# The dense rows of a perceptron layer as one fp32r matmul of 96 split rows, and no warming matmul ahead of the last features

## What was changed

The dense inputs and their weights come from the host three times, in rows 0 to 16, 32 to 48 and 64 to 80 of 96; the rest is zero. In the kernel ScalarE copies all 96 rows of each to fp32r (this rounds them), and VectorE then overwrites rows 32 to 63 of the inputs and rows 64 to 95 of the weights with what the rounding left (value minus rounded value). One fp32r matmul over the 96 rows thus adds high x high, low x high and high x low. It replaces the 17-row fp32 matmul in both lots. The matmul on other data ahead of the last features is dropped.

```diff
+DENSE_APART = 32
+DENSE = 3 * DENSE_APART
...
-        top1d_sb = parts["top1d"][0:D + 1, :]
+        top1d_sb = parts["top1d"][0:DENSE, :]
...
-        dense_sb = parts["dense"][0:D + 1, :]
+        dense_sb = parts["dense"][0:DENSE, :]
...
+        dense_split = nc.alloc_sbuf_tensor_at("dense_split", [DENSE, B], F32R, offset=mlp_at + 4 * used_x)
+        top1d_split = nc.alloc_sbuf_tensor_at("top1d_split", [DENSE, N1], F32R, offset=mlp_at + 4 * (used_x + B))
...
@@ VectorE, step
+                if edge == LAST_STEP - 1:
+                    for n, (split, whole) in enumerate(((dense_split, dense_sb), (top1d_split, top1d_sb))):
+                        rows = slice(DENSE_APART * (n + 1), DENSE_APART * (n + 2))
+                        dve.wait_ge(s_denseHigh, n + 1)
+                        nc.vector.tensor_tensor(split[rows, :], whole[rows, :], split[rows, :].bitcast(F32),
+                                                ALU.subtract).then_inc(s_denseLow, 1)
...
@@ ScalarE, step
+                if edge == LAST_STEP - 1:
+                    act.wait_ge(s_top, 16 * 6)
+                    nc.scalar.activation(dense_split[:, :], dense_sb, ACT.Copy).then_inc(s_denseHigh, 1)
+                    nc.scalar.activation(top1d_split[:, :], top1d_sb, ACT.Copy).then_inc(s_denseHigh, 1)
...
@@ TensorE, mlp1_first
+                pe.wait_ge(s_denseLow, 2)
...
-                    nc.tensor.matmul(total, top1d_sb[:, cols], dense_sb[:, rows],
+                    nc.tensor.matmul(total, top1d_split[:, cols], dense_split[:, rows],
                                      start=False, stop=True).then_inc(s_m1, 1)
...
@@ TensorE, mlp1_last
-                    nc.tensor.matmul(total, top1d_sb[:, cols], dense_sb[:, rows], start=False, stop=False)
-                keep_warm(WARM_LAST, rough_d[:, 0, :])
+                    nc.tensor.matmul(total, top1d_split[:, cols], dense_split[:, rows], start=False, stop=False)
...
@@ host
+    def three_times(v):
+        return np.tile(np.pad(v, ((0, DENSE_APART - len(v)), (0, 0))), (3, 1))
...
-        "dense": np.concatenate([a["dense_ctx"].T, np.ones((1, B), np.float32)]),
+        "dense": three_times(np.concatenate([a["dense_ctx"].T, np.ones((1, B), np.float32)])),
...
-        "top1d": np.concatenate([a["W_top1"][2 * P:], a["b_top1"][None]]),
+        "top1d": three_times(np.concatenate([a["W_top1"][2 * P:], a["b_top1"][None]])),
```

More of the change, by code:

```diff
@@ L167, in dlrm_tower @@
         x_rot = sb("x_rot", [P, SLOTS, T, C])
+        mlp_at = nc.sbuf_base - 4 * (SLOTS - MLP_AFTER % SLOTS) * T * C
         prod = sb("prod", [P, RING["P"], GT, C])
@@ L201, in dlrm_tower @@
         y_sb = parts["y"][0:1, :]
+        used_x = 2 * N1 + N1 + N1 // P * N2 + B + (N1 // P + N2 // P) * LOTS[0][1] + B
+        dense_split = nc.alloc_sbuf_tensor_at("dense_split", [DENSE, B], F32R, offset=mlp_at + 4 * used_x)
+        top1d_split = nc.alloc_sbuf_tensor_at("top1d_split", [DENSE, N1], F32R, offset=mlp_at + 4 * (used_x + B))
+        assert used_x + B + N1 <= T * C
         side = ctx.enter_context(nc.psum_tensor("side", [P, N1 // P, 512], F32))
@@ L236, in dlrm_tower @@
         s_feat = [sem("s_feat01"), sem("s_feat2")]
+        s_denseHigh = sem("s_denseHigh")
+        s_denseLow = sem("s_denseLow")
         s_m1 = sem("s_m1")
@@ L717, in layer @@
                     mm.then_inc(s_used[l], 1)
-            WARM_BEFORE, WARM_BETWEEN, WARM_LAST = 4, 4, 1
+            WARM_BEFORE, WARM_BETWEEN = 4, 4
             def keep_warm(n, unused):
```

## What the kernel has to compute

```python
e = jnp.stack([tbl_f[ids[:, f]] for f in range(32)], axis=1)     # 512 x 32 x 16
for i in range(3):                                               # x0 = h = e at first
    z = (x0[:, :, None, :] * h[:, None, :, :]).reshape(B, F * G, E)
    y = relu(einsum('oc,bce->boe', W[i], z) + b[i])              # 128 outputs
    x_keep, h = (y[:, :64], y[:, 64:]) if i != 2 else (y, y)
    xs.append(x_keep)
z = jnp.sum(jnp.concatenate(xs, axis=1), axis=2)                 # 512 x 256
h = jnp.concatenate([z, dense_ctx], axis=1)                      # 512 x 272
h = jnp.maximum(h @ W_top1 + b_top1, 0.0)                        # 512 outputs
h = jnp.maximum(h @ W_top2 + b_top2, 0.0)                        # 256 outputs
y = h @ W_top3
```

## Where the time went without the edit

| what | value |
|---|---|
| time, median of 3 (lowest to highest) | 527.06 us (525.26 to 529.51) |
| the profiled execution: time, span | 528.16 us, 526.2 us |
| mean granted TensorE clock over the span | 0.986 |
| busy: TensorE, VectorE, GpSimd, ScalarE | 93%, 83%, 75%, 52% |
| share of the chain that ended last: TensorE | 87% |
| 462.00 to 473.70 us (last chunk, layer 1): TensorE, VectorE, ScalarE busy | 11.70, 9.83, 3.73 us |
| 473.70 to 484.30 us (perceptron, first layer, first lot): TensorE, VectorE, ScalarE busy | 10.60, 2.96, 4.28 us |
| the same two stretches: granted clock | 1.00, 1.00 |
| 520.10 to 526.20 us: TensorE busy, granted clock | 3.31 us, 0.90 |

### One profiled run, no edit

One profiled execution on the slowest core, in us unless ns is written; L12 is line 12 of the kernel. 1 busy time (PEld: TensorE's weight loads), 2 busy tenths in 40 slices (PEclk: granted clock), 3 DMA queues, 4 the chain that ended last, 5 costly groups with the idle time before them and its releaser, 6 DMA issues.

```text
span 526.2 us, 5469 instructions
## 1 busy us (share of the span) xinstructions
PE 490.0 (93%) x1642; PEld 307.1 (58%) x1642; DVE 437.4 (83%) x405; ACT 273.5 (52%) x313; POOL 394.4 (75%) x260
## 2 busy tenths in 40 slices
PE   0568859999999999999999999999999999999997
PEld 0225535656565666667575657565666666574656
DVE  0374668999999999999999999999999999984650
ACT  2042346566565647474747565565647474734331
POOL 6889668788888889798889888888888474752440
PEclk9998969999999999999999999999999999999999
DMA  6668805546463717182735445463727080200000
GB/s 219 212 245 321 338 10 168 198 146 222 140 227 93 275 48 297 24 288 78 260 105 192 174 164 201 144 222 123 245 78 287 18 322 2 84 3 0 1 0 0
DMA packets 24054, 81.23 MB, mean 154 GB/s; under 512 B 4931, under 2 KB 16835, under 8 KB 19942
## 3 DMA queue, kind: packets, MB, share of 16 engines
q1 hardware_dynamic: 19942, 79.98, 42.0%
q0 software_dynamic: 4096, 1.06, 1.9%
HBM read 76.30 MB, written 4.72 MB: 154 GB/s over the span
## 4 chain that ended last, share of the span: by engine, by line
PE 87%; POOL 6%; DMA 3%; issue 2%; ACT 1%; DVE 0%; SPq 0%; DVEq 0%
PE y L704 16%; PE side L676 10%; PE side L704 10%; PE side L714 8%; PE side L716 8%; PE side L715 8%; PE y L714 7%; PE y L716 7%; PE y L715 7%; POOL emb L386 5%; PE side L680 2%; DMA x_still<-scratch 2%; PE side L777 2%; POOL low_S L396 1%; PE side L744 1%
## 5 line engine op out<-in xcount | busy, mean ns | idle before, releaser
L396 POOL TENSOR_TENSOR low_S<-rough,high_S 128x1024 fp32r<-128x1024 f32 x112 | 265.7, 2397 | 75.2 <-ACT high_S L587 75.0
L386 POOL DMA_INDIRECT emb<-in_tables,rows_sb x128 | 125.8, 983 | 36.8 <-issue 34.6
L587 ACT ACTIVATE high_S<-rough 128x1024 fp32r<-128x1024 f32 x112 | 118.5, 1058 | 52.7 <-DVE rough L474 51.6
L482 DVE TENSOR_TENSOR low_D<-rough_d,high_D 128x1024 fp32r<-128x1024 f32 x64 | 78.3, 1224 | 30.3 <-ACT high_D L587 29.8
L704 PE MATMUL y<-prod,wp_sb 128*128 128x512 f32 x200 | 94.1, 593 | 0.5 <-DVE prod L474 0.5
L474 DVE TENSOR_TENSOR rough<-x_rot,side 128x1024 f32<-128x1024 f32 x64 | 77.6, 1213 | 8.0 <-ACT side L556 8.0
L587 ACT ACTIVATE high_D<-rough_d 128x1024 fp32r<-128x1024 f32 x64 | 65.7, 1027 | 33.9 <-PE side L716 18.9
L714 PE MATMUL side<-high_S,w_high 128*128 128x512 f32 x120 | 59.5, 496 | 8.2 <-POOL low_S L396 8.2
L556 ACT ACTIVATE kept<-side,cb_sb 64x512 f32<-64x512 f32 x31 | 21.2, 683 | 86.8 <-PE side L716 86.4
L474 DVE TENSOR_TENSOR prod<-x_rot,h 128x1024 f32<-128x1024 f32 x48 | 58.4, 1216 | 1.8 <-PE side L704 1.8
L676 PE MATMUL side<-prod,w_sb 128*128 128x512 f32 x128 | 58.0, 594 | 1.6 <-DVE prod L454 1.6
(11 more groups left out here) (66 smaller groups left out, 651.5 us busy)
## 6 DMA issues: line engine op xcount, KB each, us to landing
x_rot<-scratch SPq DMA_DIRECT2D x15, 2560.0 KB, 9.1
x_rot<-scratch SPq DMA_DIRECT2D x15, 1536.0 KB, 6.2
x_still<-scratch SPq DMA_DIRECT2D x64, 64.0 KB, 3.5
scratch<-emb SPq DMA_DIRECT2D x16, 192.0 KB, 8.7
emb<-in_tables,rows_sb POOLq DMA_INDIRECT x128, 2.5
x_rot<-scratch SPq DMA_DIRECT2D x1, 2048.0 KB, 11.6
x_rot<-scratch SPq DMA_DIRECT2D x2, 768.0 KB, 6.2
x_rot<-in_w_split SPq DMA_DIRECT2D x1, 1408.0 KB, 8.7
```

The costliest lines, as they stand in the source:

```text
L386: nc.gpsimd.indirect_dma_start(out=emb[:, k, j, :], out_offset=None, in_=tables, in_offset=bass.IndirectOffsetOnAxis(ap=rows_sb[:, k, j:j ...
L396: nc.gpsimd.tensor_tensor(low["S"][:, at, :, :], rough[:, slot("rough S", k, layer, g), :, :], high["S"][:, at, :, :].bitcast(F32), ALU.su ...
L482: nc.vector.tensor_tensor(low["D"][:, at, :, :], rough_d[:, :, :], high["D"][:, at, :, :].bitcast(F32), ALU.subtract).then_inc(s_low["D"][ ...
L587: nc.scalar.activation(high[kind][:, slot(f"parts {kind}", k, layer, g), :, :], src, ACT.Copy).then_inc(s_high[layer], 1)
```

## Expected

The prediction took TensorE as the bound where the change acts: 3.7 us from the first lot plus 2.2 us from the last make 5.9 us, less about 0.3 us for a lower clock, giving 521.4 us, range 519.5 to 524.5.

## Timing with the edit

The kernel now needs 1.1% less time.

| what | before | after |
|---|---|---|
| time, median | 526.86 us (525.26 to 529.51) | 521.31 us (520.65 to 522.13) |
| ratio after / before, 95% interval | | 0.9891, 0.9865 to 0.9918 |
| span of the profiled execution | 526.2 us | 520.3 us |
| first lot's first layer, four output blocks | 10.57 us | 6.84 us |
| tail: from the last chunk's matmuls to the end of the last copy | 8.17 us | 6.35 us |

A forecast was written before the change was run, and what follows sets the result against it.

The forecast's parts named there:

- The likeliest case it named: Whole kernel: faster by over 1%, chance 0.57, against 0.38 within 1% and 0.05 slower.
- The main cause, as predicted: First lot's first layer, TensorE busy throughout: each output block saves 0.94 us, about 3.7 us for four.
- the prediction's guess that 96 rows behave like 128: First lot's first layer: 96 rows bring no short-row penalty, saving 0.94 us per output block, about 3.7 us for four.
- the case that the penalty of short rows stays: First lot's first layer: 96 rows still cost extra like 17 rows; the four blocks then save 3.0 us.
- The splitting cost nothing, as predicted: Two added operations each on ScalarE and VectorE, near 0.6 to 0.7 us each, counted as nothing, both engines being ahead.
- The fear that the larger weight loads come late: Loads some 10 us late delay the last chunk's low parts and starve TensorE: about 530 us; slower had chance 0.05.
- The prediction saved 2.2 us there: Last lot: last matmuls start at about 518.0 instead of 520.19, after the features at 517.88; 2.2 us saved.
- less 0.3 us for the clock: Very end of the kernel: a lower clock takes about 0.3 us off the gain.
- 1.2 us was predicted: Last lot: the four pairs of matmuls need about 1.2 us instead of 2.70 us, ending near 517.7.
- Of the 1.05 us almost all comes home: Last lot: dropping the 1.05 us warming matmul saves nearly its whole time; a little is lost waiting for features.
- a start 0.08 us earlier than forecast: Last lot: the last matmuls were forecast to start at about 518.0 instead of 520.19.
- The danger that the prediction named: Clock falls once the warming matmul is gone, costing 1 to 3 us and leaving the change near 523 us.

## Review

### Why the prediction was right

The forecast was 521.4 us in a range of 519.5 to 524.5 us, faster; the time is 521.31 us against 526.86 us. The likeliest case it named, faster by over 1%, holds for the median (1.1%), while the interval begins at 0.8%.

**The main cause, as predicted: TensorE time taken out of the first lot's first layer, where TensorE is the bound.** In the traces the layer fell from 10.57 to 6.84 us, so 3.73 us, and the prediction had 3.7 us. With the 96 split rows in the first lot alone, and the last lot as before, the kernel took 522.86 us against 526.29 us beside it: 3.43 of the 5.55 us.

**The 3.73 us have two sources, and the prediction's guess that 96 rows behave like 128 held.** About 2.2 us are the type: a dense matmul of 96 rows over 448 columns adds 0.75 us in fp32 and 0.20 us in fp32r. About 1.5 us are the row count: with the 17 rows merely padded to 96 by zeros, still in fp32, the layer took 9.03 us and the whole kernel 524.12 us against 526.29 us. With fp32r and only 17 rows the layer took 8.39 us. Over these 448 columns each change between 17-row and 128-row matmuls cost 0.19 to 0.20 us in either type, once going in and once coming out. In the traces TensorE then loads the weights of the next matmul together with it and not 0.37 us ahead. The Trainium skill, page "TensorEngine Tiling (Array Packing)", section "Key Properties", says that a change of the tiling mode (not of the tile alone) drains TensorE; the traces fit this, at 0.19 us a change, if 17 rows fall into a mode for short rows and 96 into the full one, which no run here shows. The price for the case that the penalty of short rows stays, 3.0 us, was too high: with 17 rows in fp32r the layer gained 2.18 us, as the fp32r matmul itself then adds 0.40 us and not 0.20 us.

**The splitting cost nothing, as predicted.** ScalarE's two copies of 0.62 us each and VectorE's two subtractions (1.26 and 0.68 us, where 0.6 to 0.7 us was counted for each) stand where these engines were ahead: the stage in which they run took 11.69 us before and after, and TensorE is busy through all three stretches behind the layer (12.08, 6.01 and 13.89 us). The fear that the larger weight loads come late did not come true: ScalarE starts the copies with no idle time ahead of them.

**In the tail, from the last chunk's matmuls to the end of the last copy, the sum was near, but one of its steps was wrong.** The prediction saved 2.2 us there, less 0.3 us for the clock; it was 1.82 us. In the last lot four pairs of matmuls (one on the first features, one dense) come ahead of those on the last features. These pairs took 1.26 us in place of 2.70 us when only their dense matmuls were new, and 1.2 us was predicted. The last features' matmuls started 1.48 us after the last chunk's, 2.28 us earlier than before. The step that failed is "Of the 1.05 us almost all comes home", the 1.05 us being the time of the warming matmul, the one whose result nobody reads. It did not fit the prediction's own sum either: with the pairs 1.5 us shorter, only 0.7 us of the 2.2 us is left for the warming matmul. With that matmul put back into the changed kernel, the last features' matmuls started 0.72 us later and ended only 0.45 us later, and the tail was only 0.26 us longer. There are three reasons. Part of it, 0.22 of 0.94 us, only fills the wait for the features. Behind it, the eight instructions on the last features take 0.85 us instead of 1.12 us; the prediction had no term for these 0.27 us. And the last four take 0.40 us instead of 0.59 us, as the clock has not fallen yet (granted clock 1.00 instead of 0.57). So the sum came near partly by luck: a start 0.08 us earlier than forecast and a clock that cost 0.19 us instead of 0.3 us make up for most of the missing 0.27 us. And most of the tail's gain (about 1.56 of 1.82 us: 8.17 to 6.61 us) belongs to the shorter dense matmuls, not to the dropped one.

**The danger that the prediction named, a lower clock for 1 to 3 us, is real, but in both profiles of the changed kernel it came only at the very end.** With the old 17-row fp32 pairs and no warming matmul, the granted clock was 0.50 in the second layer, which took 3.69 us instead of 2.01 us, and the tail grew from 8.17 to 9.19 us. With 17 rows in fp32r and no warming matmul the second layer took 3.69 us too. In the changed kernel the clock was 1.00 through that layer and fell only within the last four instructions. Whether the shorter pairs are what keeps it up is not shown: each of the other two kernels was profiled once, the changed one twice.

### What to carry to other kernels

- A short contraction between full ones costs more than its columns: pad it with zeros to a row count that behaves like its neighbours'. Here padding alone, still in fp32, saved 1.5 us of eight changes of row count in one layer. Only 17, 96 and 128 rows were run, so how many rows are needed stays open.
- A few fp32 rows can be split into high and low parts stacked in one tile's rows; one fp32r matmul then takes the place of the fp32 one (0.20 us instead of 0.75 us here), if the splitting fits an engine that runs ahead.
- Judge a warming matmul by the clock of the work behind it, and by what it delays. Its 1.05 us was worth 0.26 us in one surrounding, and in another dropping it lost 1 us, each read from one trace with it and one without.

### What the runs showed of the hardware

- The granted clock fell with hardly any idle time on TensorE ahead of it. In the changed kernel with its dense matmuls cut to 17 rows it was 1.00 up to 516.13 us, TensorE having worked almost without a gap, though for the last 3 us on matmuls of only 64 columns; after a gap of 0.43 us for ScalarE's activation it was 0.50. These are the two levels, 2.4 and 1.2 GHz. The time of sixteen instructions of 64 columns then nearly doubled, 2.01 to 3.69 us. The Trainium skill, page "TensorE: Matmul & The Clock Gate", Part 1, says that the clock is either full or half and depends on how busy TensorE has been; the two levels agree with the traces (1.00 and 0.50).
- In these traces weights are loaded ahead between matmuls of 128 and 96 rows, and not across a change from 128 to 17 rows or back. In the kernel before, the load for a 128-row matmul behind another started 0.37 us ahead of it (474.11 and 474.48 us), that for the 17-row one together with it (475.32 us). With 96 rows in fp32 the load was 0.37 us ahead again. A change in the columns of the weights shows the same: in the kernel before, behind the first lot's third layer, whose weights have one column, the load for the next matmul of 128 columns started only with it (510.28 us), and that matmul added 0.43 us instead of 0.23 us.
- Here a wait cost more than its own length: after the 0.24 us wait for the features, eight instructions took 1.12 us instead of 0.85 us. In the kernel before, the first of their weights were loaded from 519.60 us, during the warming matmul, 0.42 us ahead of their matmul; in the kernel after, that load starts together with the matmuls, at 513.81 us. That this is the whole of the 0.27 us is argued, not shown.
- VectorE's first subtraction over 32 rows and 512 columns took 1.26 us, the second, of the same shape, 0.68 us, and nearly the same in all six traces that have them. GpSimd was at work during the first 0.7 us of the first and not during the second; whether that is the cause is not shown.
